# First mixture of experts: tokens sorted by expert in DRAM, and tiles of 128 rows computed with one expert's weights

## The chip, the cores and the metric

The kernel runs on one core of a Trainium2 chip. The metric is the device time of one execution in microseconds (us).

## The reference

The kernel computes four layers of attention and feed-forward on 16 x 128 = 2,048 tokens of 256 features. The change acts on the first feed-forward part, a mixture of eight experts with two chosen per token and a shared unit of 352 that all tokens use:

```python
# x is the layer-normed input: 2,048 tokens x 256; I = 176, E = 8, TOP_K = 2, I_SH = 352
logits = x @ gate_w.T
probs = jax.nn.softmax(logits, axis=-1)
routing_weights, selected = jax.lax.top_k(probs, TOP_K)
routing_weights = routing_weights / (routing_weights.sum(axis=-1, keepdims=True) + 1e-20)
combine = jnp.sum(jax.nn.one_hot(selected, E) * routing_weights[..., None], axis=1)
out = jax.nn.silu(x @ shared_gate.T) * (x @ shared_up.T) @ shared_down.T
g = jnp.einsum('nh,eih->nei', x, expert_gate)
u = jnp.einsum('nh,eih->nei', x, expert_up)
y = jnp.einsum('nei,ehi->neh', jax.nn.silu(g) * u, expert_down)
out = out + jnp.einsum('neh,ne->nh', y, combine)
```

## The kernel before

The tokens lie in SBUF as 16 blocks of 128 (`X`). The first mixture (`moe0`) computes all eight experts and the shared unit for every token: 1,760 hidden units, padded to 14 tiles of 128, for four groups of 512 tokens, which makes 56 units of work. Each product of two matrices is made of three matmuls, since each factor is held as a high part and a low remainder; a unit has 12 matmuls of 512 columns up, one of 512 that spreads the routing shares over the hidden units, and 12 of 256 columns down. The engines work through these units in a fixed order, with two buffers for each intermediate. Beside them run the preparation of the next attention's weights (`weight_means` on VectorE, `centre_weights` on GpSimd) and the quantising of its first nine blocks of tokens (`AHEAD = 9`). The next attention (`l1_attention`) runs 128 steps of its own on the same engines and quantises the other blocks on the way.

Of the kernel before, what the change touches and what calls it, by code (L numbers as in the profile page):

```python
# [16 lines left out]
P = 128  # L17
B = 16
# [64 lines left out]
def build(nc, A, out):  # L83
    ctx = ExitStack()
    with ctx:
# [204 lines left out]
        def l0_attention(ends, scratch, beside, room):  # L290
# [46 lines left out]
            def gpsimd(e):  # L337
                begin(e, ends)
                for h in range(H):
# [11 lines left out]
                    if h >= 2:  # L351
                        lower_beside(e, h - 2)

# [41 lines left out]
            def vector(e):  # L395
# [14 lines left out]
                for b in range(4):  # L410
# [4 lines left out]
            return [bn(4), add(B), tr(B), red(4 * H), kv(2 * H)], bn  # L415


        def moe0_weights(scope, staged):

            TILES, E, RING = 14, 8, 4  # L420
            high = sb(scope, "m0_high", [P, TILES, 3 * D], F32R)
            low = sb(scope, "m0_low", [P, TILES, 3 * D], F32R)
            router = sb(scope, "m0_router", [P, KT, E])
            pick = sb(scope, "m0_pick", [P, TILES, P], F32R)
            unsplit = sb(staged, "m0_unsplit", [P, RING, 3 * D])
            pick_in = sb(staged, "m0_pick_in", [P, TILES, P])
            w_in = Slots(signals, "weights_loaded", TILES, 16, RING)
            small_in = signals("router_loaded", 2, 16)
            w_high = signals("weights_high", TILES)
            w_low = signals("weights_low", TILES)  # L430
            picked = signals("out_weights_high", 1)

            def load(e, t):
                if t >= TILES:
                    return
                if t >= RING:
                    e.wait_ge(*w_low(t - RING + 1))
                e.dma_start(unsplit[:, t % RING, :], A["m0_w"][t]).then_inc(w_in.of(t), 16)
                if t == 2:
                    e.dma_start(router[:, :, :], A["m0_router"]).then_inc(small_in.sem, 16)  # L440
                    e.dma_start(pick_in[:, :, :], A["m0_pick"]).then_inc(small_in.sem, 16)

            def split(e, t):
                if t < TILES:
                    e.wait_ge(*w_in(t + 1))
                    e.copy(high[:, t, :], unsplit[:, t % RING, :]).then_inc(w_high.sem, 1)
                if t == TILES:
                    e.wait_ge(*small_in(2))
                    e.copy(pick[:, :, :], pick_in[:, :, :]).then_inc(picked.sem, 1)

            def lower(e, t):
                e.wait_ge(*w_high(t + 1))
                e.tensor_tensor(low[:, t, :], unsplit[:, t % RING, :], high[:, t, :].bitcast(F32),
                                ALU.subtract).then_inc(w_low.sem, 1)

            return (load, split, lower), (high, low, router, pick), [w_low(TILES), picked(1)]

        def moe0(ends, weights, scratch, beside, ahead, counted, minus_half):


            high, low, router, pick = weights
            E, TILES, GROUPS = 8, 14, 4
            K = 2 * (E + 1)
            N = TILES * GROUPS
            XR = sb(scratch, "m0_xr", [P, 2, KT, 2, BANK], F32R)
            (spread, newton, norm_ahead, quantise), turn_ahead, ahead_kept, (put_ahead, affine), ahead_stored = ahead
            CT = sb(scratch, "m0_ct", [P, 2, BANK], F32R)
            CG = sb(scratch, "m0_cg", [P, 4, E + 1])
            CR = sb(scratch, "m0_cr", [P, 4, P], F32R)
            pr = sb(scratch, "m0_pr", [P, 4, E])  # L470
            lg = sb(scratch, "m0_lg", [P, 4, E])
            top8 = sb(scratch, "m0_top8", [P, 4, 8])
            one_b = sb(scratch, "m0_one", [P, 4])
            two_b = sb(scratch, "m0_two", [P, 4])
            SG = sb(scratch, "m0_sg", [P, 2, BANK])
            SC = sb(scratch, "m0_sc", [P, 2, BANK])
            HT = sb(scratch, "m0_ht", [P, 2, BANK])
            HR = sb(scratch, "m0_hr", [P, 2, 2, BANK], F32R)
            TERMS = ((0, 0), (0, 1), (1, 0))
            ends = layernorm(ends, transposed=False, first=4)  # L480
            rest_shifted = signals("var_shifted", 1)
            rest_powered = signals("var_powered", 1)
            rest = slice(4, B)
            rest_dif, rest_m2, rest_var, rest_t = (ln_t[:, m, rest] for m in range(4))
            norm = signals("x_normed", B)
            turned = signals("x_turned", B)
            kept = signals("xT_kept", B)
            xhi = signals("x_high", B)
            xlo = signals("x_low", B)
            logits = signals("moe_logits", GROUPS)  # L490
            shifted = signals("moe_shifted", GROUPS)
            prob = signals("moe_prob", GROUPS)
            shares = signals("moe_routed", GROUPS)
            share_hi = signals("m0_share_high", GROUPS)
            share_lo = signals("m0_share_low", GROUPS)
            shareT = signals("m0_share_turned", GROUPS)
            shareK = signals("m0_share_kept", GROUPS)
            up = signals("up_projected", N)
            spread_ = signals("m0_spread", N)
            silu = signals("silu", N)  # L500
            scaled = signals("m0_scaled", N)
            hid = signals("hidden", N)
            hi = signals("moe_high", N)
            lo = signals("moe_low", N)
            down = signals("down_projected", N)
            add = signals("x_added", 2 * GROUPS)
            bn = signals("x_counted", B)
            share, aux, pdown = banks[4], banks[5], banks[6:8]
            weight = (high, low)

            beside_at = {n: i for i, n in enumerate((5, 11, 17, 25, 31, 36, 41, 47))}
            turn_at = {TILES * (g + 1) + t: 4 * g + m for g in range(3) for m, t in enumerate((10, 13, 15, 20))
                       if 4 * g + m < AHEAD}

            def begun(n):

                return sum(at <= n for at in turn_at)

            def turn(e, b, n):

                to = banks[b] if b < 4 else aux
                e.wait_ge(*norm(b + 1))
                if b >= 5:
                    e.wait_ge(*xhi(b))
                if b % 4 == 0 and b >= 4:
                    e.wait_ge(*shareK(b // 4))
                if begun(n - 1):
                    e.wait_ge(*ahead_kept(begun(n - 1)))
                for k in range(KT):
                    r = e.transpose(to[:, k * P:(k + 1) * P], xnorm[:, b % 4, k * P:(k + 1) * P], ident[:, :])  # L530
                r.then_inc(turned.sem, 1)

            def route_matmul(e, g, n):
                e.wait_ge(*xhi(4 * g + 4))
                if begun(n - 1):
                    e.wait_ge(*ahead_kept(begun(n - 1)))
                for m in range(4):
                    b = 4 * g + m
                    for k in range(KT):
                        r = e.matmul(aux[:, m * E:(m + 1) * E], XT[:, k, b * P:(b + 1) * P], router[:, k, :],  # L540
                                     start=k == 0, stop=k == KT - 1)
                r.then_inc(logits.sem, 1)

            def turn_shares(e, g, n):
                e.wait_ge(*share_lo(g + 1))
                if begun(n - 1):
                    e.wait_ge(*ahead_kept(begun(n - 1)))
                for m in range(4):
                    r = e.transpose(aux[:, m * P:(m + 1) * P], CR[:, m, :].bitcast(F32), ident[:, :])
                r.then_inc(shareT.sem, 1)  # L550

            def up_project(e, n):
                g, t = n // TILES, n % TILES
                if t == 0:
                    e.wait_ge(*xlo(4 * g + 4))
                if n >= 2:
                    e.wait_ge(*hid(n - 1))
                for half in range(2):
                    for k in range(KT):
                        at = (2 * k + half) * P  # L560
                        for m, (a, b) in enumerate(TERMS):
                            r = e.matmul(banks[2 * (n % 2) + half][:, :], weight[a][:, t, at:at + P], XR[:, b, k, g % 2, :],  # L562
                                         start=k == 0 and m == 0, stop=k == KT - 1 and m == 2)
                r.then_inc(up.sem, 1)

            def spread_shares(e, n):
                g, t = n // TILES, n % TILES
                if t == 0:
                    e.wait_ge(*shareK(g + 1))
                if n >= 1:  # L570
                    e.wait_ge(*scaled(n))
                e.matmul(share[:, :], pick[:, t, :], CT[:, g % 2, :], start=True, stop=True).then_inc(spread_.sem, 1)

            def down_project(e, n):
                g, t = n // TILES, n % TILES
# [2664 lines left out]
```

## Time and profile before

| | |
|---|---|
| median of 3 runs | 2272.05 us (2270.46 to 2273.97) |
| profiled execution: time, span | 2269.32 us, 2267.5 us |
| busy share of the span | TensorE (PE) 93%, VectorE (DVE) 80%, ScalarE (ACT) 60%, GpSimd (POOL) 56% |
| granted TensorE clock | 0.989 of full speed |
| first mixture, first to last gating by ScalarE | 153.1 to 411.7 us of the span |

Times are in microseconds from the start of the span. PEld is TensorE's weight load, which overlaps its matmuls; the end of a matmul is modelled, so that the distance between the starts of two matmuls tells their pace better than the duration of one does. Idle time of an engine that is not the bottleneck costs nothing.

### The profile page before, as it was taken

To read this page: it belongs to the slowest core of one execution; us is meant where nothing else is said; L and a number is where in the kernel's file an instruction comes from. 1 tells how busy PE (TensorE), PEld (TensorE's weight loads), DVE (VectorE), ACT (ScalarE), POOL (GpSimd) and SP (SyncE) were. 2 spreads that over 40 slices of the span, in tenths; PEclk is the share of its full clock that TensorE was granted. 3 is DMA by queue.
4 is the path that set the end of the run, shared out by engine and by line. 5 is a ranking of instruction groups with operands and counts; after the bars stand their busy time and mean duration, and the time that the engine had idled before them with its cause. 6 is when DMAs were issued, how large, how long until landed. Compare 5 with 4: busy or idle time off the path is not lost. (4 is left out here: it accounts for less than half of the span.)

```text
span 2267.5 us, 43824 instructions
## 1 busy us (share of the span) xinstructions
PE 2103.3 (93%) x14554; PEld 1770.4 (78%) x14554; DVE 1818.3 (80%) x3860; ACT 1353.7 (60%) x3406; POOL 1273.8 (56%) x1973
## 2 busy tenths in 40 slices
PE   5989999899999998999998999999899999679998
PEld 2358888789988887999997788888788888346666
DVE  5885687688999999888888677778687887688997
ACT  2223454588888887888885433333454555687775
POOL 4923344288899999888886111110344444655444
PEclk9999999999999999999999999999999999899999
DMA  4211021310000020000001300001000000002010
GB/s 139 86 40 75 38 89 56 112 54 15 15 15 17 20 93 15 18 15 20 18 6 32 105 25 26 22 22 58 14 6 9 8 6 1 1 6 69 29 37 20
DMA packets 39934, 82.41 MB, mean 36 GB/s; under 512 B 6048, under 2 KB 25824, under 8 KB 35776
## 3 DMA queue, kind: packets, MB, share of 16 engines
q1 hardware_dynamic: 39712, 79.60, 10.5%
q8 instruction: 120, 1.97, 0.4%
q14 instruction: 102, 0.84, 0.1%
HBM read 67.00 MB, written 12.58 MB: 35 GB/s over the span
## 5 line engine op out<-in xcount | busy, mean ns | idle before, releaser
L1619 PE MATMUL bank<-l_wr,l_xq 128*128 128x256 f32 (+1 forms) x1024 | 210.9, 348 | 2.2 <-ACT l_raw L1727 1.3
L1004 PE MATMUL bank<-m_xr,m_wgr 128*128 128x512 f32 x864 | 209.8, 391 | 0.0
L1727 ACT COPY l_raw<-bank 128x512 f32<-128x512 f32 x256 | 137.8, 592 | 81.9 <-PE bank L1625 47.7
L1004 PEld LDWEIGHTS bank<-m_xr,m_wgr 128*128 128x128 f32 x864 | 157.6, 188 | 30.0 <-issue 0.2
L1943 POOL TENSOR_TENSOR l_tiny<-l_tiny,l_minus_half 128x6 f32<-128x6 f32 x128 | 170.2, 1330 | 10.6
L1619 PEld LDWEIGHTS bank<-l_wr,l_xq 128*128 128x128 f32 x1024 | 156.5, 189 | 19.4 <-issue 2.7
L922 POOL TENSOR_TENSOR m_wgr<-m_wg,m_wgr 128x512 fp32r<-128x512 f32 x18 | 23.4, 1298 | 260.9 <-ACT m_wgr L911 260.9
L1656 PE MATMUL bank<-l_wpr,l_cat 128*128 128x256 f32 x1024 | 166.1, 305 | 0.2 <-POOL l_cat L1993 0.2
L1993 POOL TENSOR_TENSOR l_cat<-l_yo,l_eo 128x512 fp32r<-128x512 bf16 x128 | 153.6, 1200 | 17.9 <-DVE l_yo L1361 15.0
L2324 POOL TENSOR_TENSOR l_pr<-l_pr,l_rowsum 128x512 f32<-128x512 f32 x64 | 67.4, 1053 | 151.7 <-DVE l_rowsum L2292 151.7
L1333 POOL TENSOR_SCALAR l_stage<-l_stage,l_means,l_full_scale 128x128 f32<-128x128 f32 x80 | 71.6, 908 | 141.5 <-DVE l_means L1320 141.5
L2835 ACT ACTIVATE l_pr<-bank,l_negmax 128x256 f32<-128x256 f32 x256 | 118.0, 474 | 51.2 <-DVE l_negmax L2867 50.4
L1713 ACT ACTIVATE xn_T<-bank,l_negmax 128x128 f32<-128x128 f32 x512 | 145.1, 363 | 5.3 <-DVE l_negmax L1885 5.2
L1984 POOL TENSOR_TENSOR xn_T<-xn_T,l_rowsum 128x512 f32<-128x512 f32 x128 | 140.6, 1098 | 8.6 <-DVE l_rowsum L1870 8.6
L1656 PEld LDWEIGHTS bank<-l_wpr,l_cat 128*128 128x128 f32 x1024 | 139.7, 189 | 7.1 <-POOL l_cat L1993 0.6
L562 PE MATMUL bank<-m_xr,m_high 128*128 128x512 f32 x448 | 144.4, 403 | 0.2 <-DVE m_ht L749 0.2
L1634 PE MATMUL bank<-xn_T 128*128 128x128 f32 x1024 | 135.3, 275 | 3.3 <-ACT xn_T L1742 3.3
L1885 DVE TENSOR_REDUCE l_negmax<-bank 128x4 f32<-128x512 f32 x128 | 88.3, 690 | 62.4 <-PE bank L1634 62.3
L1643 PE MATMUL bank<-xn_T,l_raw 128*128 128x256 f32 x512 | 132.7, 382 | 5.5 <-DVE l_yo L1842 3.3
L1634 PEld LDWEIGHTS bank<-xn_T 128*128 128x128 f32 x1024 | 129.0, 191 | 8.7 <-ACT xn_T L1742 4.2
L1062 ACT ACTIVATE m_sg<-bank 128x512 f32<-128x512 f32 x72 | 43.1, 599 | 152.9 <-PE bank L1004 152.9
L1667 PE MATMUL bank<-ident,l_raw 128*128 128x128 f32 x768 | 112.0, 282 | 22.7 <-DVE l_raw L1874 22.3
(403 smaller groups left out, 6332.7 us busy)
## 6 DMA issues: line engine op xcount, KB each, us to landing
l_stage<-in_l_w SPq DMA_DIRECT2D x8, 1024.0 KB, 4.8
l_xs<-l_saved SPq DMA_DIRECT2D x25, 256.0 KB, 2.6
l_centred<-l_stage SPq DMA_DIRECT2D x6, 1024.0 KB, 4.1
l_stage<-l_centred SPq DMA_DIRECT2D x6, 1024.0 KB, 4.9
m_unsplit<-in_m_w SPq DMA_DIRECT2D x14, 384.0 KB, 3.3
m_wg<-in_m_gu SPq DMA_DIRECT2D x18, 256.0 KB, 2.6
x_norm<-in_ctxT_b SPq DMA_DIRECT2D x32, 128.0 KB, 2.0
l_stage<-in_l_wp SPq DMA_DIRECT2D x4, 1024.0 KB, 4.9
```

Source lines behind the costliest of these rows:

```text
L562: r = e.matmul(banks[2 * (n % 2) + half][:, :], weight[a][:, t, at:at + P], XR[:, b, k, g % 2, :], start=k == 0 and m == 0, stop=k == KT - ...
L1004: r = e.matmul(banks[2 * (n % 2) + half][:, :], WGR[:, u % 2, a, k, half, :], XR[:, b, k, cols], start=k == 0 and m == 0, stop=k == KT - 1 ...
L1619: r = e.matmul(to, XQ[:, q % 2, v, k, :], WR[:, j, part, k, h0 * P:h1 * P], start=k == 0 and part == 0, stop=k == KT - 1 and part == 1)
L1634: r = e.matmul(pscore[:, h * P:(h + 1) * P], QT[:, n % 2, h, :], QT[:, n % 2, 4 + h // 2, :], start=True, stop=True)
L1643: r = e.matmul(pout[:, 2 * x * P:2 * (x + 1) * P], RAW[:, n % 6, 6 + x, :], tok(PT[:, n % 2, 2 * x:2 * x + 2, :]), start=True, stop=True)
L1656: r = e.matmul(pacc[:, 0:D], CAT[:, n % 2, h, :], WPR[:, j, part, h, :], start=j == 0 and h == 0 and part == 0, stop=j == J - 1 and h == 3 ...
L1713: r = e.activation(PR[:, n % 2, h, :], pscore[:, h * P:(h + 1) * P], ACT.Exp, bias=negmax[:, n % 2, h:h + 1])
L1727: r = e.copy(tok(RAW[:, n % 6, 4 * m:4 * m + 4, :]), bank[:, :])
L1943: pool_own.did(e.tensor_tensor(r0, var, minus_half[:, :], ALU.pow))
L1984: e.tensor_tensor(PR[:, n % 2, :, :], PR[:, n % 2, :, :], bc(rowsum[:, n % 2, :], 2, P), ALU.mult).then_inc(s_prob.sem, 1)
L1993: e.tensor_tensor(tok(CAT[:, n % 2, :, :]), YO[:, n % 2, :], EO[:, :], ALU.subtract).then_inc(s_cat.sem, 1)
L2835: r = e.activation(PR[:, n % 2, h, :], scores[h // 2][:, (h % 2) * D:(h % 2 + 1) * D], ACT.Exp, bias=negmax[:, n % 2, h:h + 1], accum_out= ...
```

## The change

The shared unit is computed for each of the 16 blocks of tokens. For the experts the tokens are handled in two halves of eight blocks. For each half, VectorE and TensorE work out for each token the slots of its two experts in a list sorted by expert, in which each expert's rows begin at a multiple of 128; GpSimd scatters the normed rows to DRAM by 16 indirect transfers; 23 tiles of 128 rows are loaded back, transposed, and computed with the weights of one expert, whose number TensorE loads into a register and uses in the addresses of its matmuls; the results are stored to DRAM, gathered for each token by indirect transfers, scaled and added. For the second half this last part lies in the next attention. Hidden values are made with tokens on partitions and are transposed before the down projection. Half of the centring of the next attention's weights moves from GpSimd to ScalarE, and four blocks instead of nine are quantised ahead. The diff, cut to its core (`route_choose`, `route_mark`, `route_place` and `route_slots` are chains of small VectorE operations on 128 x 64 elements; `route_choose` and `route_mark` have eight `max` and eight `match_replace` in them):

```diff
+            E, TILES, SHARED, HALF = 8, 23, B, 8
+            N = SHARED + 2 * TILES
+            W_UP, W_ALL, BASE = 176, 1216, 8 * 1216
...
+            wm_at = {9: 0, 11: 1, 17: 2, 19: 3, 30: 4, 32: 5, 39: 6, 41: 7}
+            cs_at = {11: 0, 13: 1, 18: 2, 20: 3, 31: 4, 33: 5, 40: 6, 42: 7}
+            keep_at = {15: 0, 16: 1, 23: 2, 25: 3, 35: 4, 37: 5}
+            mix_at = {46: 0, 47: 1, 48: 2, 49: 3, 54: 4, 56: 5, 58: 6, 60: 7}
+            turn_at = {52: 0, 54: 1, 56: 2, 58: 3}
...
+            def expert_cols(table, n, a, b):
+                i = n - SHARED
+                return table[:, 0:BASE].rearrange("p (e c) -> p e c", e=E)[:, bass.ds(expert_of[i], 1), a:b]
 
             def up_project(e, n):
-                g, t = n // TILES, n % TILES
-                if t == 0:
-                    e.wait_ge(*xlo(4 * g + 4))
+                e.wait_ge(*xlo(n + 1))
+                if n == 1:
+                    e.wait_ge(*xlo(HALF))
                 if n >= 2:
                     e.wait_ge(*hid(n - 1))
-                for half in range(2):
+                X8 = XR[:, n % 8, :, :, :]
+                if n < SHARED:
+                    for half in range(2):
+                        to = banks[2 * (n % 2) + half][:, 0:2 * W_UP]
+                        for k in range(KT):
+                            at = BASE + k * 4 * W_UP + half * 2 * W_UP
+                            for m, (table, part) in enumerate(((high, 0), (high, 1), (low, 0))):
+                                r = e.matmul(to, X8[:, part, k, :], table[:, at:at + 2 * W_UP],
+                                             start=k == 0 and m == 0, stop=k == KT - 1 and m == 2)
+                else:
+                    i = n - SHARED
+                    h = i // TILES
+                    if i % TILES == 0:
+                        e.wait_ge(*route(h + 1))
+                    expert_of[i] = e.value_load(expert[0:1, h, i % TILES:i % TILES + 1], min_val=0, max_val=E - 1)
+                    to = banks[2 * (n % 2)][:, 0:2 * W_UP]
                     for k in range(KT):
-                        at = (2 * k + half) * P
-                        for m, (a, b) in enumerate(TERMS):
-                            r = e.matmul(banks[2 * (n % 2) + half][:, :], weight[a][:, t, at:at + P], XR[:, b, k, g % 2, :],
-                                         start=k == 0 and m == 0, stop=k == KT - 1 and m == 2)
+                        cols = expert_cols(high, n, k * 2 * W_UP, (k + 1) * 2 * W_UP)
+                        e.matmul(to, X8[:, 0, k, :], cols, start=k == 0, stop=False)
+                        e.matmul(to, X8[:, 1, k, :], cols, start=False, stop=False)
+                    for k in range(KT):
+                        cols = expert_cols(low, n, k * 2 * W_UP, (k + 1) * 2 * W_UP)
+                        r = e.matmul(to, X8[:, 0, k, :], cols, start=False, stop=k == KT - 1)
                 r.then_inc(up.sem, 1)
 
+            def turn_hidden(e, n):
+                e.wait_ge(*hid(n + 1))
                 if n >= 1:
-                    e.wait_ge(*scaled(n))
-                e.matmul(share[:, :], pick[:, t, :], CT[:, g % 2, :], start=True, stop=True).then_inc(spread_.sem, 1)
+                    e.wait_ge(*lo(n))
+                for t, (at, w) in enumerate(widths(n)):
+                    r = e.transpose(hidden_t[0:w, t * P:(t + 1) * P], HN[:, n % 2, at:at + w], ident[:, :])
+                r.then_inc(hturned.sem, 1)
 
             def down_project(e, n):
-                g, t = n // TILES, n % TILES
                 e.wait_ge(*lo(n + 1))
-                for s in range(4):
-                    if t == 0 and g >= 1 and s % 2 == 0:
-                        e.wait_ge(*add(2 * (g - 1) + s // 2 + 1))
-                    for m, (a, b) in enumerate(TERMS):
-                        r = e.matmul(pdown[s // 2][:, (s % 2) * D:(s % 2 + 1) * D], HR[:, n % 2, a, s * P:(s + 1) * P],
-                                     weight[b][:, t, 2 * D:3 * D], start=t == 0 and m == 0 and s % 2 == 0,
-                                     stop=t == TILES - 1 and m == 2 and s % 2 == 1)
+                if 1 <= n <= SHARED:
+                    e.wait_ge(*add(n))
+                elif n > SHARED:
+                    e.wait_ge(*y_kept(n - SHARED))
+                to = banks[6][:, 0:D]
+                parts = widths(n)
+                for t, (at, w) in enumerate(parts):
+                    if n < SHARED:
+                        cols = BASE + 8 * W_UP + t * D
+                        hw, lw = high[0:w, cols:cols + D], low[0:w, cols:cols + D]
+                    else:
+                        hw = expert_cols(high, n, 4 * W_UP + t * D, 4 * W_UP + (t + 1) * D)[0:w]
+                        lw = expert_cols(low, n, 4 * W_UP + t * D, 4 * W_UP + (t + 1) * D)[0:w]
+                    e.matmul(to, HR[0:w, n % 2, 0, t, :], hw, start=t == 0, stop=False)
+                    e.matmul(to, HR[0:w, n % 2, 1, t, :], hw, start=False, stop=False)
+                    r = e.matmul(to, HR[0:w, n % 2, 0, t, :], lw, start=False, stop=t == len(parts) - 1)
                 r.then_inc(down.sem, 1)
 
...
+                for b in range(HALF + 2):
+                    if b < HALF:
+                        turn(e, b)
+                    if b >= 2:
+                        route_matmul(e, b - 2)
                 for n in range(N + 2):
+                    if n < N:
                         up_project(e, n)
                     if n >= 2:
                         down_project(e, n - 2)
+                    if 1 <= n <= N:
+                        turn_hidden(e, n - 1)
+                    if HALF <= n + 3 < N:
+                        turn(e, n + 3)
+                    if HALF <= n + 1 < SHARED:
+                        route_matmul(e, n + 1)
+                    if n in (3, 18):
+                        count_rows(e, n // 18)
                     if n in turn_at:
+                        if turn_at[n] >= 1:
+                            e.wait_ge(*ahead_kept(turn_at[n]))
+                        turn_ahead(e, turn_at[n], banks[3])
...
+            def keep_y(e, n):
+                i = n - SHARED
+                e.wait_ge(*down(n + 1))
+                if i >= 3:
+                    e.wait_ge(*y_out(i - 2))
+                e.copy(YS[:, i % 3, :], banks[6][:, 0:D]).then_inc(y_kept.sem, 1)
...
+                    if SHARED <= n - 2:
+                        keep_y(e, n - 2)
+                    if 1 <= n <= N:
+                        put_high(e, n - 1)
+                    if HALF <= n + 3 < N:
+                        put_x(e, n + 3)
+                    if n in (0, 15):
+                        exponent(e, n // 15)
+                    if n in cs_at:
+                        centre_second(e, cs_at[n])
                     if n in turn_at:
+                        put_ahead(e, turn_at[n], banks[3])
                     if n - 1 in turn_at:
                         affine(e, turn_at[n - 1], 0)
...
+            def add_shared(e, n):
+                e.wait_ge(*down(n + 1))
+                e.scalar_tensor_tensor(X[:, n, :], banks[6][:, 0:D], gates[:, 4:5], X[:, n, :],
+                                       ALU.mult, ALU.add).then_inc(add.sem, 1)
+
+            def back_at(b):
+                return 2 * (b % 2) if b < HALF else 2
+
+            def combine(e, b):
+
+                h, m, at = b // HALF, b % HALF, back_at(b)
+                e.wait_ge(*rows(b + 1))
+                e.wait_ge(*add(b + 1))
+                dve_own.did(e.scalar_tensor_tensor(X[:, b, :], xnorm[:, at, :], shares[:, h, 0, m:m + 1], X[:, b, :],
+                                                   ALU.mult, ALU.add))
+                e.wait_ge(*dve_own.all())
+                e.scalar_tensor_tensor(X[:, b, :], xnorm[:, at + 1, :], shares[:, h, 1, m:m + 1], X[:, b, :],
+                                       ALU.mult, ALU.add).then_inc(mixed.sem, 1)
+                e.wait_ge(*mixed(b + 1))
                 e.bn_stats(stats[:, b, :], X[:, b, :]).then_inc(bn.sem, 1)
 
...
+                    if n == 15:
+                        route_shift(e, 1)
+                    if n in (1, 16):
+                        route_choose(e, n // 16)
+                    if n in (2, 17):
+                        route_mark(e, n // 17)
+                    if n in (4, 19):
+                        route_place(e, n // 19)
+                    if n in (5, 20):
+                        route_slots(e, n // 20)
+                    if n in wm_at:
+                        weight_means(e, wm_at[n])
+                    if n in mix_at:
+                        combine(e, mix_at[n])
...
+            def scatter(e, h):
+                e.wait_ge(*route(h + 1))
+                e.wait_ge(*norm(HALF * (h + 1)))
+                e.wait_ge(*cleared(2))
+                for m in range(HALF):
+                    for c in range(2):
+                        e.indirect_dma_start(out=sorted_x[h], out_offset=bass.IndirectOffsetOnAxis(slots[:, h, c, m:m + 1], axis=0),
+                                             in_=XN[:, HALF * h + m, :], in_offset=None).then_inc(scattered.of(h), 16)
+
+            def gather(e, b):
+
+                h, m, at = b // HALF, b % HALF, back_at(b)
+                if m == 0:
+                    e.wait_ge(*scattered(2))
+                    for i in range(TILES * (h + 1) - 3, TILES * (h + 1)):
+                        e.wait_ge(*y_out(i + 1))
+                before = b - 2 if b < HALF else b - 1
+                if before >= 0:
+                    e.wait_ge(*mixed(before + 1))
+                for c in range(2):
+                    e.indirect_dma_start(out=xnorm[:, at + c, :], out_offset=None, in_=sorted_y[h],
+                                         in_offset=bass.IndirectOffsetOnAxis(slots[:, h, c, m:m + 1], axis=0)).then_inc(rows.of(b), 16)
+
+            def gpsimd(e):
+                e.wait_ge(*rest_shifted(1))
+                e.tensor_tensor(rstd[:, rest], rest_var, bc(minus_half[:, 0], 1, HALF), ALU.pow).then_inc(rest_powered.sem, 1)
+                scatter(e, 0)
+                for i in range(4):
+                    centre_first(e, i)
+                scatter(e, 1)
+                for i in range(4, 8):
+                    centre_first(e, i)
+                for b in range(4):
+                    gather(e, b)
+                power(e, 0)
+                for b in range(4):
+                    affine(e, b, 1)
+                    gather(e, 4 + b)
+
+            def sync(e):
+                begin(e, ends)
+                e.wait_ge(*zeroed(1))
+                load_turn(e, 0)
+                load_turn(e, 1)
+                for h in range(2):
+                    e.dma_start(sorted_x[h].rearrange("(i p) d -> p i d", p=P), bc(zero[:, :], 1, TILES)).then_inc(cleared.sem, 16)
+                for n in range(N + 8):
+                    i = n - 9
+                    if 0 <= i < 2 * TILES:
+                        if i % TILES == 0:
+                            e.wait_ge(*scattered(i // TILES + 1))
+                        e.wait_ge(*turned(max(SHARED + i - 3, HALF)))
+                        h, j = i // TILES, i % TILES
+                        e.dma_start(XG[:, i % 4, :], sorted_x[h][j * P:(j + 1) * P, :]).then_inc(xg_in.of(i), 16)
+                    i = n - 3 - SHARED
+                    if 0 <= i < 2 * TILES:
+                        h, j = i // TILES, i % TILES
+                        e.wait_ge(*y_kept(i + 1))
+                        e.dma_start(sorted_y[h][j * P:(j + 1) * P, :], YS[:, i % 3, :]).then_inc(y_out.of(i), 16)
+                    if n in keep_at:
+                        i = keep_at[n]
+                        keep_turn(e, i)
+                        load_turn(e, i + 2)
+                    if n - 6 in turn_at:
+                        store_ahead(e, turn_at[n - 6])
+
...
+            def centre_second(e, i):
+                u = i % 2
+                e.wait_ge(*s_mean(i + 1))
+                cross = turns[i] % 2
+                for h in range(6):
+                    w = room[:, u, (8 + h) * P:(9 + h) * P]
+                    if cross and h >= 4:
+                        r = e.activation(w, w, ACT.Identity, bias=minus_means[:, u, h:h + 1])
+                    else:
+                        v = 3 if cross else h // 4
+                        r = e.activation(w, w, ACT.Identity, bias=minus_means[:, u, h:h + 1], scale=full_scale[:, v, 1:2])
+                if not cross:
+                    w = room[:, u, 14 * P:16 * P]
+                    r = e.activation(w, w, ACT.Copy, scale=full_scale[:, 2, 1:2])
+                r.then_inc(s_cent_a.sem, 1)
 
...
-        AHEAD = 9
+        AHEAD = 4
...
-                    if s == 30:
+                    if s == 14:
                         refine_rows(e)
+                    if 14 <= s < 30 and s % 2 == 0:
+                        combine(e, 8 + (s - 14) // 2)
+                    if s == 29:
+                        spread_last(e)
+                    if s == 31:
+                        refine_last(e)
                     if r == 1 and AHEAD <= s // J < B:
...
+                    if 13 <= s < 29 and s % 2 == 1:
+                        gather(e, 8 + (s - 13) // 2)
+                    if s == 30:
+                        power_last(e)
```

## Rows read from the trace of the kernel before

**Rows 1.** Timeline of the first mixture: start, us, engine, line, operation

```profile
253.32 0.40 PE L562 MATMUL bank<-m_xr,m_low 128*128 128x512 f32 x1
...
254.72 0.40 PE L562 MATMUL bank<-m_xr,m_low 128*128 128x512 f32 x1
```

**Rows 2.** Groups by form, 150 to 415 us: busy us, mean ns | idle before

```profile
L1445 ACT ACTIVATE ahead_yq<-ahead_xb,l_in_add,l_in_mul 128x128 bf16<-128x128 f32 x72 | 29.7, 484 | 0.0
...
L699 DVE TENSOR_TENSOR m_xr<-xn_T,m_xr 128x256 fp32r<-128x256 f32 x12 | 5.4, 451 | 0.0
...
L627 ACT COPY xn_T<-bank 128x256 f32<-128x256 f32 x12 | 4.4, 366 | 0.0
```

**Rows 3.** Stretches: busy us and instructions of each engine; first mixture, then attention without, with quantising

```profile
225.00:250.00 25.00, 25.00 (x144) 21.75 (x143) 18.15 (x37) 8.68 (x19) 12.23 (x15) 1.00 0.09 37
...
500.00:525.00 25.00, 25.00 (x176) 23.19 (x175) 21.61 (x45) 21.15 (x49) 22.30 (x37) 1.00 0.08 22
...
650.00:675.00 25.00, 23.98 (x166) 21.84 (x166) 23.33 (x47) 21.31 (x51) 23.00 (x37) 1.00 0.05 17
```

More of the change, by code:

```diff
@@ L456, in moe0_weights @@
[L456 to L480, printed above, removed]
@@ new lines, in lower, with moe0_routing @@
+                e.tensor_tensor(low[:, t * COLS:(t + 1) * COLS], unsplit[:, t % RING, :],
+                                high[:, t * COLS:(t + 1) * COLS].bitcast(F32), ALU.subtract).then_inc(w_low.sem, 1)
+            return (load, split, lower), (high, low, router, order, upto), [w_low(CHUNKS), small_in(3)]
+        def moe0_routing(scope):
+            slots = sb(scope, "m0_slots", [P, 2, 2, 8], I32)
+            shares = sb(scope, "m0_shares", [P, 2, 2, 8])
+            return slots, shares
@@ new lines, in moe0 @@
+        def moe0(ends, weights, scratch, beside, ahead, counted, minus_half, routed):
+            high, low, router, order, upto = weights
+            slots, shares = routed
+            load_turn, keep_turn, weight_means, centre_first, centre_second, s_ready = beside
+            (spread, newton, norm_ahead, quantise), turn_ahead, ahead_kept, (put_ahead, affine), power, store_ahead, ahead_stored = ahead
+            E, TILES, SHARED, HALF = 8, 23, B, 8
+            N = SHARED + 2 * TILES
+            W_UP, W_ALL, BASE = 176, 1216, 8 * 1216
+            XN = XT[:, :, :].rearrange("p k t -> p (k t)").rearrange("p (b d) -> p b d", b=B)
+            YS, XG = XN[:, 0:3, :], XN[:, 3:7, :]
+            sorted_x = [nc.dram_tensor(f"m0_sorted{h}", (TILES * P, D), F32).ap() for h in range(2)]
+            sorted_y = [nc.dram_tensor(f"m0_results{h}", (TILES * P, D), F32).ap() for h in range(2)]
+            XR = sb(scratch, "m0_xr", [P, 8, 2, KT, P], F32R)
+            SG = sb(scratch, "m0_sg", [P, 2, 2 * W_UP])
+            HN = sb(scratch, "m0_hn", [P, 2, 2 * W_UP])
+            HR = sb(scratch, "m0_hr", [P, 2, 2, 3, P], F32R)
+            M9 = sb(scratch, "m0_chosen", [P, 9, E])
+            pr = sb(scratch, "m0_pr", [P, HALF, E])
+            lg = sb(scratch, "m0_lg", [P, HALF, E])
+            rep = sb(scratch, "m0_rep", [P, HALF, E])
+            CG = sb(scratch, "m0_cg", [P, HALF, E])
+            top8 = sb(scratch, "m0_top8", [P, HALF, 8])
+            one_b = sb(scratch, "m0_one", [P, HALF])
+            two_b = sb(scratch, "m0_two", [P, HALF])
+            tiles = sb(scratch, "m0_tiles", [P, E])
+            until = sb(scratch, "m0_until", [P, E])
+            first_at = sb(scratch, "m0_first", [P, E])
+            of_tile = sb(scratch, "m0_of_tile", [1, 24, E])
+            tile_sum = sb(scratch, "m0_tile_sum", [1, 24])
+            expert = sb(scratch, "m0_expert", [1, 2, 24], I32)
+            zero = sb(scratch, "m0_zero", [P, D])
+            ends = layernorm(ends, transposed=False, first=HALF)
@@ L519, in turn @@
[L519 to L528, printed above, removed]
+            add = signals("x_added", SHARED)
+            y_kept = signals("outputs_kept", 2 * TILES)
+            y_out = Slots(signals, "stored", 2 * TILES, 16, 3)
@@ new lines, in moe0, with place, turn @@
+            turn_at = {52: 0, 54: 1, 56: 2, 58: 3}
+            def place(m):
+                return (banks[(2, 3, 6, 7)[m % 4]] if m < HALF else banks[7])[:, 0:D]
+            def turn(e, m):
+                to = place(m)
+                if m < SHARED:
+                    e.wait_ge(*norm(m + 1))
+                    src = XN[:, m, :]
+                else:
+                    e.wait_ge(*xg_in(m - SHARED + 1))
+                    src = XG[:, (m - SHARED) % 4, :]
+                if m >= HALF:
+                    e.wait_ge(*xlo(m))
+                elif m >= 4:
+                    e.wait_ge(*xlo(m - 3))
@@ L529, in turn @@
                 for k in range(KT):
-                    r = e.transpose(to[:, k * P:(k + 1) * P], xnorm[:, b % 4, k * P:(k + 1) * P], ident[:, :])
+                    r = e.transpose(to[:, k * P:(k + 1) * P], src[:, k * P:(k + 1) * P], ident[:, :])
                 r.then_inc(turned.sem, 1)
[L533 to L550, printed above, removed]
+            def route_matmul(e, b):
+                e.wait_ge(*xlo(b + 1))
+                if b == HALF:
+                    e.wait_ge(*route(1))
+                for k in range(KT):
+                    for part in range(2):
+                        r = e.matmul(routing[:, b * E:(b + 1) * E], XR[:, b % 8, part, k, :].bitcast(F32), router[:, k, :],
+                                     start=k == 0 and part == 0, stop=k == KT - 1 and part == 1)
+                if b % HALF == HALF - 1:
+                    r.then_inc(logits.sem, 1)
@@ new lines, in count_rows @@
+            def count_rows(e, h):
+                e.wait_ge(*chosen(h + 1))
+                at = 2 * P + h * 72
+                flat = M9[:, :, :].rearrange("p b e -> p (b e)")
+                e.matmul(routing[:, at:at + 72], order[:, 0, :], flat, start=True, stop=False)
+                for s in range(1, 9):
+                    r = e.matmul(routing[:, at + s * E:at + 72], order[:, 1, :], flat[:, 0:(9 - s) * E], start=False, stop=s == 8)
+                r.then_inc(placed.sem, 1)
+            def expert_cols(table, n, a, b):
+                i = n - SHARED
+                return table[:, 0:BASE].rearrange("p (e c) -> p e c", e=E)[:, bass.ds(expert_of[i], 1), a:b]
@@ L831, in vector @@
[L831 to L841 removed]
+                    if n < HALF:
+                        normalise(e, HALF + n)
@@ L857, in moe1 @@
+            stage(sync=sync, tensor=tensor, scalar=scalar, vector=vector, gpsimd=gpsimd)
+            left_y = [y_out(2 * TILES - 2), y_out(2 * TILES - 1), y_out(2 * TILES)]
+            return [bn(HALF), down(N), y_kept(2 * TILES)] + ahead_stored, (gather, combine, left_y)
         def moe1(ends, scratch, load_beside):
@@ L1325, in centre_weights @@
                 cross = turns[i] % 2
-                for k in range(KT):
-                    for h in range(6):
-                        w = room[:, u, (8 * k + h) * P:(8 * k + h + 1) * P]
-                        if cross and h >= 4:
-                            r = e.tensor_scalar(w, w, means[:, u, k, h:h + 1], None, ALU.subtract)
-                        else:
-                            v = 3 if cross else h // 4
-                            r = e.tensor_scalar(w, w, means[:, u, k, h:h + 1], full_scale[:, v, k:k + 1], ALU.subtract, ALU.mult)
-                    if not cross:
-                        w = room[:, u, (8 * k + 6) * P:(8 * k + 8) * P]
-                        r = e.tensor_scalar(w, w, full_scale[:, 2, k:k + 1], None, ALU.mult)
@@ L1348, in l1_staging @@
             ready = (in_mul, in_add, head_w, head_b, smooth, coef, minus_half, s_ready, saved)
-            weights = (order, at, loaded, s_cent, load, unsplit, unsplit_out)
-            return room, load_small, invert, constants, first_loads, weight_means, first_centres, (ready, weights)
+            weights = (order, at, loaded, (s_cent, s_cent_a), load, unsplit, unsplit_out)
+            beside = (load_turn, keep_turn, weight_means, centre_first, centre_second, s_ready)
+            return room, load_small, invert, constants, beside, (ready, weights)
@@ L1433, in put @@
                 e.wait_ge(*s_turned(b + 1))
+                if b >= 2:
+                    e.wait_ge(*s_scaled_p(b - 1))
                 e.copy(XB[:, b % 2, :, :].rearrange("p k t -> p (k t)"), at[:, 0:KT * P]).then_inc(s_xb.sem, 1)
             def affine(e, b, half):
-                if b == 0 and half == 0:
-                    e.wait_ge(*s_ready(1))
+                e.wait_ge(*s_ready(1))
                 e.wait_ge(*s_xb(b + 1))
```

533 lines of the change are left out of this document (252 added, 281 removed).

## The prediction

> Ahead of the change the first mixture is bound by TensorE: in the stretch shown it is busy for all of its 25 us, with VectorE at 18 and ScalarE at 9 [rows 3]. A unit is 25 matmuls, so 144 in 25 us make 4.34 us a unit, about 243 us for 56 units. Six matmuls of 512 columns start in 1.40 us, 0.233 us each [rows 1]; thirteen of them leave about 0.11 us for each of the twelve of 256 columns.
>
> The change halves the columns: 56 units of 9,728 become 16 shared tiles of 6,528 and 46 expert tiles of 3,648. Scaled by width, a matmul of 352 columns takes 0.16 us and a transpose, as an estimate, 0.12 us. A shared tile is then 2.9 us of matmuls, with transposes and routing 4.0, an expert tile 1.6 us, with four transposes 2.1. That is 64 + 97 = 161 us of TensorE in place of 243 and some 20 of turns and routing.
>
> I do not expect it to stay TensorE-bound. From one down projection of an expert tile to the next run two ScalarE copies of 256 columns (0.37 us each), one VectorE subtraction (0.45) and 0.9 us of matmuls [rows 2]: 2.2 us, or 2.5 with the loaded expert number and computed addresses, 115 us for 46. Shared tiles, 4.2 us each: 67. Whatever else stands in the in-order queues stalls tiles this short: half of the centring now on ScalarE (seven operations at about 0.41 us from [rows 2], eight times) 15 us, weight means, routing and the waits for gathered rows 35. With 5 us for the longer start the stage takes 237 us in place of 262.
>
> The attention behind it gets back five blocks of quantising, where steps run 5% slower (166 matmuls in 25 us against 176 [rows 3]), 7 us over 20 steps, and 16 gathers and eight sums, 5 us. Net gain 13 us; some overlap puts me at 2252.
>
> The strongest way to the other side: the register load and the address arithmetic stand in TensorE's queue and make an expert tile 3.4 us, 41 us more, which ends at 2293.
>
> I predict 2252 us, 2205 to 2295; faster 0.62, same 0.07, slower 0.31.

## The result, and the profile after

| | before | changed |
|---|---|---|
| median of 13 runs each | 2273.97 us | 2281.65 us |
| ratio, 95% interval | | 1.005 (1.0031 to 1.0069) |
| span of the profiled execution | 2267.5 us | 2284.3 us |
| granted TensorE clock in it | 0.989 | 0.969 |

The change made the kernel slower by 0.5% by the ratio (the two medians lie 7.7 us apart), where about 1% faster was forecast. The changed kernel's runs lie between 2278.4 and 2299.4 us, and the four longest (2286 us and more) have a mean granted clock of 0.969 or less against 0.971 to 0.975 in the others; the profiled execution is one of these four.

The page of the changed kernel, engines and granted clock in 40 slices:

```profile
PE 2065.4 (90%) x14339; PEld 1742.7 (76%) x14346; DVE 1801.6 (79%) x3975; ACT 1352.3 (59%) x3514; POOL 1313.6 (58%) x2023
...
PEclk9989898999999999999999999999999999897999
```

TensorE has lost only 38 us of busy time out of 2103, though the columns of the first mixture are halved: it counts as busy at half clock too, and the granted clock is lower in slices of the mixture (the third, fifth and seventh) and near the end (the 37th, at 0.7), where it was at 9 tenths or more before.

Gating operations of the mixture, and evictions of the attention's projections (duration, then first and last start), changed kernel:

```profile
L681 ACT ACTIVATE m_sg<-bank x62: 291/318/468, 161.2 to 387.0; 128x176 f32<-128x176 f32 x46, 128x352 f32<-128x352 f32 x16
```

```profile
L1911 ACT COPY l_raw<-bank x256: 570/591/646, 408.5 to 1214.4; 128x512 f32<-128x512 f32 x128
```

The same evictions before:

```profile
L1727 ACT COPY l_raw<-bank x256: 572/591/647, 427.4 to 1209.7; 128x512 f32<-128x512 f32 x128
```

The attention begins 18.9 us earlier than before (408.5 against 427.4), but lasts 805.9 us instead of 782.3, 23.6 us longer, and ends 4.7 us later. This shift hardly changes until the last attention, whose score matmuls begin 4.2 us later (2047.6 against 2043.4). There the profiled execution loses another 11 us. Score matmuls of the last attention, before and then changed:

```profile
L2752 PE MATMUL bank<-l_ck,l_xq x512: 374/374/478, 2043.4 to 2245.5; 32*128 32x256 f32 x171
```

```profile
L2946 PE MATMUL bank<-l_ck,l_xq x512: 374/374/792, 2047.6 to 2260.7; 32*128 32x256 f32 x171
```

Stretches of the changed mixture (busy us of PE, PEld, DVE, ACT and POOL, granted clock, DMA share, GB/s): shared tiles; six expert tiles beside the second routing; two more; twenty in the middle; twelve; the last ones beside gathers; the way to the attention. The first of [rows 3] is what it was before.

```profile
161.00:228.00 67.00, 64.75 (x479) 63.13 (x478) 41.95 (x151) 28.60 (x76) 25.71 (x29) 1.00 0.31 108
228.00:250.00 22.00, 16.23 (x102) 14.44 (x101) 18.11 (x81) 10.51 (x34) 7.83 (x10) 0.91 0.58 193
250.00:257.00 7.00, 6.65 (x38) 6.02 (x38) 4.02 (x13) 3.39 (x12) 5.92 (x8) 0.80 0.42 133
257.00:334.00 77.00, 55.69 (x323) 49.85 (x322) 29.10 (x75) 33.60 (x106) 30.22 (x37) 0.87 0.59 200
334.00:363.00 29.00, 27.57 (x187) 24.72 (x187) 19.33 (x60) 15.86 (x52) 14.80 (x20) 1.00 0.52 152
363.00:387.00 24.00, 16.06 (x94) 13.83 (x93) 15.95 (x39) 11.21 (x35) 10.34 (x16) 0.91 0.27 85
387.00:409.00 22.00, 16.02 (x105) 14.77 (x104) 12.08 (x21) 7.88 (x14) 2.90 (x3) 0.71 0.38 129
```

The sixteen shared tiles keep TensorE at full clock and busy for 64.75 of 67 us, 4.2 us a tile. In the fifth stretch expert tiles run at about 2.5 us each. In the fourth, twenty tiles take 77 us, 3.8 us each, with TensorE idle for 21 us, at 0.87 of its clock, and with DMA at 0.59.

An undisturbed expert tile, timeline of the changed kernel (start, us, engine, line, operation, idle before):

```profile
258.21 0.37 ACT L698 COPY xn_T<-bank 128x256 f32<-128x256 f32 x1 [0.39 <-PE bank L637]
...
258.48 0.37 ACT L691 CAST m_hr<-bank 88x256 fp32r<-88x256 f32 x1
...
258.88 0.42 DVE L831 TENSOR_TENSOR m_hr<-bank,m_hr 88x256 fp32r<-88x256 f32 x1 [0.69 <-ACT m_hr L691]
...
259.47 0.35 PE L635 MATMUL bank<-m_high,m_hr 88*128 x1
...
260.45 0.37 ACT L698 COPY xn_T<-bank 128x256 f32<-128x256 f32 x1 [0.46 <-PE bank L637]
```

From the copy of one result (L698) over the rounding of the next hidden tile (L691) and the subtraction (L831) to its down projection (L635) and the next copy runs a chain of 2.24 us, its links about as long as in [rows 2] (0.37, 0.37 and 0.42 us here). The same chain a few tiles later, with the transfers issued by SyncE (SPq) before it:

```profile
262.50 0.33 SPq L1432 DMA_DIRECT2D l_stage<-in_l_w  x1
...
263.37 0.44 SPq L999 DMA_DIRECT2D m_results<-xn_T  x1
...
265.39 0.47 SPq L1437 DMA_DIRECT2D l_centred<-l_stage  x1
...
269.79 0.37 ACT L698 COPY xn_T<-bank 128x256 f32<-128x256 f32 x1 [6.86 <-DMA m_results<-xn_T]
...
271.02 0.57 PE L635 MATMUL bank<-m_high,m_hr 88*128 x1 [6.13 <-DVE m_hr L831]
...
271.40 0.41 PE L636 MATMUL bank<-m_high,m_hr 88*128 x1
```

The copy needs one of three buffers, and the store that empties it (`m_results<-xn_T`) had not landed: ScalarE waited 6.86 us and TensorE 6.13 us, and the matmuls after that took 0.41 us in the place of 0.28 us, at a granted clock of 0.50 from 271.0 to 275.5 us. The store was issued at 263.37 us, 0.87 us after a 1 MB load of attention weights (L1432), and landed 6.3 us later; a 1 MB store of centred weights (L1437) followed it. From 264.9 to 271.0 us the DMA share was 1.01: the 16 engines were busy all the time.

VectorE's bf16 operations and GpSimd's gathers in the attention (434 to 531 us) of the changed kernel (busy us, mean ns | idle before):

```profile
L1527 DVE TENSOR_SCALAR l_eo<-l_yo 128x512 uint16<-128x512 uint16 x11 | 6.5, 592 | 0.0
L1529 DVE TENSOR_SCALAR l_eo<-l_eo 128x512 bf16<-128x512 bf16 x11 | 6.3, 574 | 0.4
```

```profile
L961 POOL DMA_INDIRECT x_norm<-m_results,m_slots x11 | 13.2, 1197 | 3.6 <-issue 2.5 <-DVE x_resident L854 1.1
```

The first of these two in the attention before (453 to 550 us) is

```profile
L1357 DVE TENSOR_SCALAR l_eo<-l_yo 128x512 uint16<-128x512 uint16 x14 | 4.0, 285 | 0.0
```

so that its mean is twice as long beside the gathers. The mean mixes two kinds. Gather, bf16 operations and a GpSimd multiplication (L2178) in the changed kernel:

```profile
465.43 1.66 POOL L961 DMA_INDIRECT x_norm<-m_results,m_slots  x1 [0.30 <-issue]
...
466.16 0.29 DVE L1527 TENSOR_SCALAR l_eo<-l_yo 128x512 uint16<-128x512 uint16 x1
...
466.49 1.84 DVE L1529 TENSOR_SCALAR l_eo<-l_eo 128x512 bf16<-128x512 bf16 x1
467.12 1.05 POOL L2178 TENSOR_TENSOR xn_T<-xn_T,l_rowsum 128x512 f32<-128x512 f32 x1
...
473.16 1.81 POOL L2178 TENSOR_TENSOR xn_T<-xn_T,l_rowsum 128x512 f32<-128x512 f32 x1
474.00 1.12 DVE L1527 TENSOR_SCALAR l_eo<-l_yo 128x512 uint16<-128x512 uint16 x1
```

The first L1527 lies wholly beside a gather and takes 0.29 us, as before. The L1529 behind it begins in the last 0.60 us of the gather and ends only 0.16 us after the multiplication; the second L1527 begins beside the multiplication and ends 0.15 us after it. Of the 45 such bf16 operations from 434 to 531 us ten took 0.55 to 1.96 us, and each of the ten ended 0.14 to 0.28 us after a GpSimd operation on a 128x512 tile, nine times this multiplication. The three longest (1.83 us and more) had begun in the last 0.60 us of a gather. In the kernel before three of 57 were long (0.65 to 1.1 us), also ending behind its multiplication.

### The profile page after: what moved, and what is told of

Read it like the earlier page. It is cut to its first block, busy times and chain, and to the rows that moved or that the text cites. A ratio compares the mean times of both kernels' runs of the same rounds, so it can differ in the third digit from the quotient of the medians.

```text
span 2284.3 us, 44579 instructions
## 1 busy us (share of the span) xinstructions
PE 2065.4 (90%) x14339; PEld 1742.7 (76%) x14346; DVE 1801.6 (79%) x3975; ACT 1352.3 (59%) x3514; POOL 1313.6 (58%) x2023
## 4 chain that ended last, share of the span: by engine, by line
PE 56%; DVE 19%; issue 7%; ACT 5%; POOL 4%; DMA 2%; SPq 0%; DVEq 0%; ACTq 0%; POOLq 0%
PE bank L1159 6%; PE bank L1801 6%; PE bank L1816 4%; PE bank L1175 3%; PE bank L2946 3%; PE bank L1849 3%; PE bank L1838 3%; PE bank L1825 3%; DVE l_raw L2058 3%; PE bank L1807 3%; PE bank L2958 2%; PE bank L2311 2%; PE bank L1857 2%; DVE x_resident L1305 2%; PE bank L2973 1%
## 5 line engine op out<-in xcount | busy, mean ns | idle before, releaser
L1801 PEld LDWEIGHTS bank<-l_wr,l_xq 128*128 128x128 f32 x1024 | 157.0, 190 | 18.9 <-issue 1.6
L2178 POOL TENSOR_TENSOR xn_T<-xn_T,l_rowsum 128x512 f32<-128x512 f32 x128 | 140.2, 1095 | 0.8 <-DVE l_rowsum L2054 0.7
L2058 DVE TENSOR_TENSOR l_raw<-l_raw,l_tiny 128x768 f32<-128x768 f32 x128 | 138.4, 1081 | 0.0
L2400 ACT ACTIVATE l_pr<-l_sm,l_negmax 128x128 f32<-128x128 f32 x256 | 99.6, 391 | 50.9 <-DVE l_negmax L2482 50.7
```

The lines of the kernel that those rows point to most:

```text
L1801: r = e.matmul(to, XQ[:, q % 2, v, k, :], WR[:, j, part, k, h0 * P:h1 * P], start=k == 0 and part == 0, stop=k == KT - 1 and part == 1)
L2058: e.tensor_tensor(heads(n), heads(n), bc(tiny[:, n % 2, 3, :], 2, P), ALU.mult).then_inc(s_norm.sem, 1)
L2178: e.tensor_tensor(PR[:, n % 2, :, :], PR[:, n % 2, :, :], bc(rowsum[:, n % 2, :], 2, P), ALU.mult).then_inc(s_prob.sem, 1)
```

## The experiments

### Late gathers and sums left out

The second half's gathers and sums are taken out of the attention; only the statistics of those blocks are kept.

```diff
-                    if 13 <= s < 29 and s % 2 == 1:
-                        gather(e, 8 + (s - 13) // 2)
...
-                        combine(e, 8 + (s - 14) // 2)
+                        count_only(e, 8 + (s - 14) // 2)     # bn_stats alone
```

> The changed kernel without the eight gathers pairs and the eight sums that stand in the next attention: the second half of the tokens does not get its expert results. Theory: these sixteen gathers and the sums cost about 17 of the 23.6 us by which the attention became longer (its steps 4 to 20), so the attention shortens by 14 to 19 us and the kernel takes 2260 to 2268 us. Rival: the five blocks of quantising that moved into the attention cost most; then it shortens by 8 us at most and the kernel stays above 2273 us.

```profile
L1915 ACT COPY l_raw<-bank x256: 572/591/655, 411.8 to 1203.6; 128x512 f32<-128x512 f32 x128
```

```profile
L1531 DVE TENSOR_SCALAR l_eo<-l_yo 128x512 uint16<-128x512 uint16 x14 | 4.0, 285 | 0.0
```

The attention lasts 791.8 us, 14.1 us less than in the changed kernel, and the bf16 operation (L1531 here) is back at 285 ns. The kernel took 2269.85 us, a ratio of 0.9988 (0.9978 to 0.9998) to the kernel before, about 2 us above the band that was expected. So gathers and sums together are the larger part of the 23.6 us.

### Late sums one column wide

```diff
-                        combine(e, 8 + (s - 14) // 2)
+                        combine(e, 8 + (s - 14) // 2, 1)     # X[:, b, 0:1] in place of X[:, b, :]
```

> The changed kernel with all gathers and waits, but the sums of the second half are one column wide instead of 256, so most of the expert results of the second half are not added. Theory: the gathers on GpSimd, which also stretch VectorE's bf16 operations (0.57 us against 0.29), are the larger part; narrowing the sums frees 16 x 0.31 us = 5 us of VectorE and shortens the attention by 4 to 7 us, to about 2276 us. Rival: the sums themselves are the cost, and it shortens by 12 us or more, to 2269 us or less.

```profile
L1911 ACT COPY l_raw<-bank x256: 570/591/648, 410.0 to 1213.3; 128x512 f32<-128x512 f32 x128
```

The attention lasts 803.3 us, 2.6 us less than in the changed kernel, below the 4 to 7 us of the theory; the kernel took 2283.27 us, ratio 1.0059 (1.0032 to 1.0086). The two bf16 operations took 544 and 703 ns on average here (438 to 542 us), so they are stretched without the wide sums too. Most of the 14.1 us thus hangs on the gathers with their waits, and not on the width of the sums.

### Four blocks ahead, in the kernel before

```diff
-        AHEAD = 9
+        AHEAD = 4
...
-                    if s == 30:
+                    if s == 14:
                         refine_rows(e)
```

> The kernel before with one part of the change alone: four blocks quantised ahead instead of nine, and the small operations for the other two groups of four left out. Nothing of the result is left out. Theory: the five blocks cost 4 to 6 us in the attention and give back about 1 us in the mixture, so 2276 to 2279 us. Rival: this part explains most of the attention's 23.6 us; then 2285 us or more.

```profile
L1723 ACT COPY l_raw<-bank x256: 571/592/647, 423.9 to 1212.7; 128x512 f32<-128x512 f32 x128
```

The attention lasts 788.8 us, 6.5 us more than the 782.3 us before, and begins 3.5 us earlier, 423.9 us. So this part of the change costs 3 us net up to the attention's end. The kernel took 2280.24 us, ratio 1.0039 (1.0021 to 1.0058), more than those 3 us and 1 us above the theory's band; the profiled execution, at 2274.08 us, does not show where the rest lies.

### Small transfers beside the mixture

```diff
-                e.dma_start(room[:, i % 2, :], A["l1_w"][turns[i]]).then_inc(w_in.of(i), 16)
+                e.dma_start(room[:, i % 2, 0:P], A["l1_w"][turns[i]][:, 0:P]).then_inc(w_in.of(i), 16)
...
-                e.dma_start(centred[turns[i]], room[:, i % 2, :]).then_inc(s_kept.of(i), 16)
+                e.dma_start(centred[turns[i]][:, 0:P], room[:, i % 2, 0:P]).then_inc(s_kept.of(i), 16)
```

> The changed kernel with the 1 MB loads and stores of the next attention's weights beside the first mixture cut to one sixteenth of their size, all waits kept; the centred weights of six of eight blocks are not what they should be (the attention loads the uncentred ones). Theory: stores of expert tiles queue behind these transfers, ScalarE waits 20 us for them and TensorE drops to half clock after each wait; the 20 tiles from the ninth on take 52 to 58 us instead of 77, and the kernel 2255 to 2263 us. Rival: the centring work itself in the queues of ScalarE and VectorE holds the tiles up; then the 20 tiles take 70 us or more and the kernel stays above 2273 us.

```profile
L681 ACT ACTIVATE m_sg<-bank x62: 291/317/466, 161.5 to 364.9; 128x176 f32<-128x176 f32 x46, 128x352 f32<-128x352 f32 x16
```

```profile
257.00:312.00 55.00, 49.41 (x322) 42.90 (x323) 29.24 (x76) 32.99 (x106) 29.79 (x37) 1.00 0.43 138
```

The copies of expert results in the twenty tiles, changed kernel and then this one (idle before, by what ended it):

```profile
L698 ACT COPY xn_T<-bank 128x256 f32<-128x256 f32 x20 | 7.4, 370 | 31.9 <-DMA m_results<-xn_T 20.5 <-PE bank L637 11.4
```

```profile
L698 ACT COPY xn_T<-bank 128x256 f32<-128x256 f32 x20 | 7.4, 369 | 10.9 <-PE bank L637 8.6 <-DMA m_results<-xn_T 2.3
```

The same twenty tiles take 55 us at full clock, and the last gating comes at 364.9 us, 22.1 us earlier. All centring work was kept (the same 106 ScalarE and 37 GpSimd operations in the stretch), so that the rival falls. The kernel took 2263.71 us, ratio 0.9967 (0.9945 to 0.999), 0.7 us above the band that was expected.

### Fewer up matmuls in an expert tile

```diff
-                    for k in range(KT):
-                        cols = expert_cols(low, n, k * 2 * W_UP, (k + 1) * 2 * W_UP)
-                        r = e.matmul(to, X8[:, 0, k, :], cols, start=False, stop=k == KT - 1)
```

> The changed kernel without two of the six up matmuls of each expert tile (the product with the low part of the weights is left out, so the result is a little less exact). TensorE then has about 2 x 0.16 = 0.32 us less to do in a tile. Theory: an expert tile is bound by the chain from one down projection over two ScalarE copies and one VectorE subtraction to the next, in which the up matmuls do not stand; the eleven undisturbed tiles 44 to 55 take 27 to 29 us as in the changed kernel (28.3), and all 45 gaps from tile 16 to 61 lose 5 us at most. Rival: TensorE bounds the tile; then the eleven tiles take 25 us or less and the 45 gaps lose 12 us or more.

```profile
L678 ACT ACTIVATE m_sg<-bank x62: 293/318/467, 161.4 to 385.7; 128x176 f32<-128x176 f32 x46, 128x352 f32<-128x352 f32 x16
```

```profile
334.00:363.00 29.00, 25.70 (x168) 21.25 (x167) 18.54 (x58) 16.38 (x54) 14.39 (x19) 1.00 0.51 150
```

Eleven undisturbed tiles take 28.1 us against 28.3, and the last gating comes 1.3 us earlier: a third of the up matmuls taken out is worth little. TensorE does not bound these tiles, though it was busy for 27.57 of 29 us in them. The one run of this kernel took 2288.99 us beside 2272.91 us for the kernel before; its time says nothing beyond the stretch.

## Why the prediction was wrong

The main cause of the slower time: the mixture, with half its TensorE columns, gives the next attention a start only 18.9 us earlier, and that attention, in which the second half's expert results are now gathered and added, takes 23.6 us longer, 805.9 us in place of 782.3. It ends 4.7 us later; in the profile the rest of the loss arises in the last attention of the program. Of the 23.6 us, 14.1 went when the sixteen gathers and eight sums of the second half were taken out of the attention, which alone turned the ratio to the kernel before from 1.005 to 0.9988 (0.9978 to 0.9998). Quantising four blocks ahead in place of nine, done alone in the kernel before, made the attention 6.5 us longer. If the two add up, some 3 us of the 23.6 are not assigned. The mixture gained no more than 18.9 us because its expert tiles waited for transfers: with the 1 MB transfers of weights beside it cut to a sixteenth it ended 22.1 us sooner, and the kernel took 0.9967 of the time before.

The forecast was 20 us less. Up to the end of this attention it came out as 4.7 us more, and the 24.7 us between are 11.6 in the attention (23.6 against a forecast of 12), 6.1 in the mixture (18.9 against 25) and 7 of an addend without a row.

**The step that failed: the price of gathers and sums in the attention.** The prediction gave 16 gathers and eight sums 5 us, without a row and without a wait; they cost 14.1. It did not weigh them against what VectorE and GpSimd had free there. The same steps in the kernel before, in the changed kernel and with gathers and sums out (us, then busy us of PE, PEld, DVE, ACT and POOL, granted clock, DMA share, GB/s):

```profile
454.00:552.00 98.00, 92.74 (x630) 84.17 (x629) 86.00 (x163) 83.27 (x185) 83.14 (x133) 1.00 0.12 39
```

```profile
435.00:552.00 117.00, 99.64 (x636) 86.44 (x636) 110.70 (x207) 90.34 (x204) 104.80 (x158) 0.99 0.13 42
```

```profile
438.00:542.00 104.00, 94.93 (x636) 84.71 (x635) 97.90 (x194) 89.34 (x205) 88.75 (x148) 1.00 0.10 34
```

GpSimd had 15 of 98 us free, and sixteen gathers at the measured 1.2 us are 19 us of its time. In the changed kernel VectorE is busy for 110.7 and GpSimd for 104.8 of 117 us, and TensorE for only 99.6. The prediction also left the operations already there at their durations. They did not keep them: a bf16 operation of 128x512 on VectorE went from a mean of 285 to 592 ns in the stretch with gathers and back to 285 ns without them. When the sums alone were narrowed to one column, the attention shortened by only 2.6 us, so the larger part comes with the gathers: their issue on GpSimd, the stretched VectorE operations and the waits. How these three share it was not separated.

The mean hides how they are stretched. One that lay wholly beside a gather took 0.29 us. Ten of 45 took 0.55 to 1.96 us, and each of these ended 0.14 to 0.28 us after a GpSimd operation on a 128x512 tile; only the three longest had begun beside a gather, in its last 0.60 us. In the kernel before three of 57 were that long, and without gathers and sums nine of 60, from 0.51 to 1.09 us. These times suggest that the gathers, beside their own end, shift GpSimd's other operations onto those of VectorE; no run varied that shift alone.

On VectorE and GpSimd the Trainium skill, page "SBUF — State Buffer", section "SBUF: two separate sides", says that the two share a pair of SBUF ports under an exclusive lock: of a GpSimd operation and a VectorE operation in a 2-port performance mode (or with two inputs in SBUF, when the GpSimd operation reads SBUF), the one that starts first holds it for its whole length while the other waits. The trace agrees in that the long VectorE operations ended just behind a GpSimd operation (0.14 to 0.28 us); it does not show the lock itself.

**Right: expert tiles are not bound by TensorE.** The prediction put 2.5 us for a tile on the chain of a ScalarE copy, a second one, a VectorE subtraction and the down projection. Eleven undisturbed tiles took 28.3 us, 2.57 each, and with two of the six up matmuls removed they took 28.1 us. (The four terms add up to 2.09 us, not the 2.2 that was written, and 0.3 us for the loaded expert number had no row; the same chain in the trace is 2.24 us.) This is why halved columns cannot halve the stage: TensorE's own work was not the limit of the expert tiles. The shared tiles, in which TensorE was busy for 64.75 of 67 us, came at 4.2 us, as forecast.

**Near in size, wrong in cause: the stalls in the mixture.** The stage was forecast to end 25 us sooner and the attention began 18.9 us sooner. The prediction allowed 15 us for centring moved to ScalarE (its own factors, seven operations of 0.41 us eight times, make 23) and 35 us, without a row, for weight means, routing and gathered rows. It had no term for transfers. ScalarE waited 20.5 us in twenty tiles for stores of 128 KB, and after the longest of these waits TensorE's matmuls took 0.41 us in the place of 0.28 us, at half clock (0.50 granted from 271.0 to 275.5 us). With the 1 MB transfers of the attention's weights cut to a sixteenth, all centring operations kept, those twenty tiles fell from 77 to 55 us, the mixture ended 22.1 us sooner and the kernel took 0.9967 (0.9945 to 0.999) of the time before. The median landing of a 128 KB store in that stretch was 3.8 us, and 2.0 us with small transfers. The longest wait was for a store issued 0.87 us after a 1 MB load, and the DMA engines were busy throughout it (share 1.01). Whether the stores stood behind the large transfers in their queue or shared busy engines with them was not separated.

For queues the Trainium skill, page "DMA: Bandwidth & Descriptors", section "Queues, rings and completion order", states that on each DMA engine descriptors are consumed in ring order, though a later one may finish its write before an earlier one. A small store issued behind a 1 MB load by the same engine would wait as the trace shows, 6.3 us to landing; the runs do not tell this from shared bandwidth.

**The rival named in the prediction did not happen.** A register load and address arithmetic that lengthen each tile to 3.4 us were its way to a slower kernel; undisturbed tiles at 2.57 us rule that out.

**Quantising was nearly right:** 7 us were forecast, 6.5 measured in the attention.

**An addend without a row.** The terms gave a net gain of 13 us; 2252 us took another 7 us for "some overlap", which nothing in the rows carried and nothing in the result bore out.

**Not foreseen: the clock at the start of the last attention.** In the profiled execution TensorE stood at half clock for 30 us where it had full clock before, and this attention's score matmuls span 11 us more:

```profile
2056.00:2086.00 30.00, 30.00 (x189) 21.31 (x191) 17.01 (x37) 16.62 (x64) 15.53 (x26) 0.50 0.07 19
```

```profile
2052.00:2082.00 30.00, 27.34 (x291) 19.11 (x290) 26.50 (x58) 23.13 (x89) 18.98 (x38) 1.00 0.10 27
```

The first line is the changed kernel, the second the kernel before. The code there is the same. It also happened in the profiles without the late gathers and with narrow sums, and not in the one with small transfers; what decides it stays open. Without it, what is left of the loss in the profile is the 4.2 us by which the last attention begins later and some 1.6 us behind its score matmuls.

## What to carry to other kernels

When a change takes work from the busiest engine, first write down the chain of one new unit over all engines, and then every large transfer that runs beside the unit's own loads and stores: with three buffers, 1 MB transfers beside 128 KB ones stopped tiles of 2.5 us for up to 7 us. Work that is put off into the next stage is to be priced by what the engines have free in that stage, here about 12% on VectorE and 15% on GpSimd, and the operations already there may become longer too. A short stall can cost twice: after one of 6.13 us TensorE stood at half clock, and the next tile took 4.7 us instead of 2.5.

## What the runs showed of the hardware

- With indirect transfers on GpSimd (1.2 us each in the attention) two of VectorE's bf16 operations of 128x512 took 592 and 574 ns on average instead of 285 and 294, and without them 285 and 294 again. One that lay wholly beside a transfer took 0.29 us; the ten of 45 that took 0.55 us or more ended 0.14 to 0.28 us after a GpSimd operation on a 128x512 tile.
- After an idle time of 6.13 us TensorE's matmuls were at half clock (granted 0.50 from 271.0 to 275.5 us; 0.41 us for 0.28 us in the profile), and the next tile took 4.7 us instead of 2.5.
- An indirect scatter of 128 rows of 1 KB took GpSimd 0.96 us in the mixture, in a stretch in which VectorE is busy for 29.1 of 77 us, and an indirect gather of as much 1.2 us in the attention.
- Matmuls whose addresses hold a register ran at the pace of fixed ones: up matmuls of 352 columns start 0.16 us apart in an expert tile and in a shared tile.
